# Shared expert, routed experts and final normalisation in one block, with tokens routed in two parts

**Trace summary.** The page is one execution under the profiler, slowest core; times in us unless marked ns, Lnnn a source line. Parts: engine busy times, 40 slices in busy tenths (PEclk is TensorE's granted clock), DMA queues, the critical chain, the costliest instruction groups (busy, mean ns, idle before and its releaser), DMA issues. The chain is left out here.

```text
span 538.6 us, 14412 instructions
## 1 busy us (share of the span) xinstructions
PE 433.5 (80%) x5191; PEld 295.9 (55%) x5191; DVE 374.3 (69%) x857; ACT 307.4 (57%) x546; POOL 323.4 (60%) x433
## 2 busy tenths in 40 slices
PE   5999889999999998899966599916999999994000
PEld 2444435555555554445535589905999999993000
DVE  3558768787878789978223765504899989893195
ACT  1147868787878877567625567703454554541035
POOL 5412677566565766268886778720566666666185
PEclk9999989999999999969997899967999999998555
DMA  3233444545355542422211111129211111100453
GB/s 88 81 99 100 127 129 111 168 110 147 100 159 149 158 124 66 139 68 61 65 36 50 55 53 42 42 80 296 63 47 46 45 44 33 38 27 21 158 203 106
DMA packets 63127, 50.29 MB, mean 93 GB/s; under 512 B 7354, under 2 KB 54596, under 8 KB 63060
## 3 DMA queue, kind: packets, MB, share of 16 engines
q1 hardware_dynamic: 58516, 40.91, 27.0%
q0 software_dynamic: 4544, 8.47, 4.9%
HBM read 24.96 MB, written 22.95 MB: 89 GB/s over the span
## 5 line engine op out<-in xcount | busy, mean ns | idle before, releaser
L554 DVE TENSOR_REDUCE row_max<-s_ps 128x2 f32<-128x512 f32 x256 | 164.9, 683 | 47.1 <-PE s_ps L712 44.5
L413 ACT ACTIVATE probs<-ring_ps 128x1024 f32<-128x1024 f32 x128 | 130.8, 1023 | 57.5 <-PE ring_ps L730 57.4
L1653 POOL DMA_INDIRECT results<-gated,dest x78 | 78.7, 1010 | 64.2 <-DVE gated L1754 51.1
L1725 ACT ACTIVATE hid_r<-h_ps_r,bias 128x256 f32<-128x256 f32 x156 | 61.2, 475 | 75.2 <-PE h_ps_r L1390 75.2
L712 PE MATMUL s_ps<-qk_stack 24*128 24x256 f16 x512 | 86.4, 275 | 10.5 <-DVE row_max L554 5.3
L730 PE MATMUL ring_ps<-qk_stack 26*128 26x256 f16 x512 | 86.1, 276 | 0.0
L1357 POOL DMA_INDIRECT slots<-rows,slot_at x64 | 70.5, 1102 | 20.8 <-issue 17.8
L712 PEld LDWEIGHTS s_ps<-qk_stack 24*128 24x128 f16 x512 | 34.2, 93 | 68.2 <-issue 29.0
L748 PE MATMUL av_ps<-probs,v_aug 128*32 128x256 f32 x1024 | 71.0, 396 | 0.0
L1402 PE MATMUL y_ps_r<-w,hid_r 128*128 x312 | 58.2, 220 | 0.0
L1403 PE MATMUL y_ps_r<-w,hid_r 128*128 x312 | 58.0, 219 | 0.0
(11 more groups left out here) (208 smaller groups left out, 1033.8 us busy)
## 6 DMA issues: line engine op xcount, KB each, us to landing
qk_stack<-qk_rows SPq DMA_DIRECT2D x64, 96.0 KB
slots<-empty_row SPq DMA_DIRECT2D x13, 390.0 KB, 5.0
qk_rows<-qk_parts SPq DMA_DIRECT2D x16, 256.0 KB, 2.6
experts<-results SPq DMA_DIRECT2D x8, 512.0 KB, 6.9
rows_in<-slots SPq DMA_DIRECT2D x3, 1040.0 KB, 10.9
w_stage<-in_w_fc SPq DMA_DIRECT2D x9, 256.0 KB, 3.2
w_stage<-in_w_proj SPq DMA_DIRECT2D x9, 256.0 KB, 3.8
x_t<-in_x_t SPq DMA_DIRECT2D x16, 128.0 KB, 2.1
```

The source lines that it names most:

```text
L413: nc.scalar.activation(probs[:, n % PROBS], ring(key), ACT.Exp, scale=SCORE_SCALE).then_inc(ring_emptied, 1)
L554: nc.vector.tensor_reduce(row_max[:, h], s1_ps[:, h % 2], AX_X, ALU.max, negate=True).then_inc(max_done, 1)
L1653: nc.gpsimd.indirect_dma_start(out=a["results"][:, :], out_offset=bass.IndirectOffsetOnAxis(ap=dest[:, t.buf, half:half + 1], axis=0), in_ ...
L1725: act_ = nc.scalar.activation(hid[:, t.buf % 2, cols], h_ps[:, t.buf % 2, cols], ACT.Gelu_apprx_tanh, scale=1.0 / UNIT, bias=bias[:, t.buf ...
```

**Starting point.**

| what | us |
| --- | --- |
| median of 3 runs (547.49 to 755.07) | 550.89 |
| the profiled execution's own time | 540.4 |
| its span | 538.6 |
| first instruction of the shared expert | 285.8 |
| last send of a token tile, start | 352.8 |
| first and last read of slots, issue | 359.4, 368.7 |
| last send of a result tile, start | 495.7 |
| first read of results, issue | 504.8 |

**Computes.**

```python
# x: [16, 256, 128], 4096 tokens of 128; 16 heads of 8; 8 experts, 2 chosen per token, hidden width 512
x = layernorm(x + attention(x))
shared = gelu(x @ Wfc_s + bfc_s) @ Wproj_s + bproj_s
probs = softmax(x @ Wr)
topk_p, topk_i = top_k(probs, 2)
topk_p = topk_p / sum(topk_p, axis=-1, keepdims=True)
gate = zeros((4096, 8)).at[arange(4096)[:, None], topk_i].add(topk_p)
routed = zeros_like(x)
for e in range(8):
    h = gelu(x @ Wfc[e] + bfc[e]) @ Wproj[e] + bproj[e]
    routed = routed + h * gate[:, e:e + 1]
return layernorm(x + shared + routed)
```

**Change tried.** The three stages behind attention become one block, `share_route_and_normalise`. Tokens are split into tiles 0 to 23 and 24 to 31. Each part has slots of its own, 55 and 23 tiles of 128 (78 tiles, as before), and each slot tile belongs to one expert. Tiles 16 to 23 are routed in attention's last steps, and 14 sends are made inside attention. Before the experts start, the 48 sends of the first part are made; the 16 of the second are made between the first results' sends. The shared expert's first layer takes four token tiles at once (512 columns) and one of four hidden chunks at a time, and its bias goes into the activation instead of a matmul. The routed experts take 128 slots at a time. The weighting by the gate moves from VectorE to ScalarE, and the expert biases are copied ahead, during the shared expert. The results of the first part are read back after its last send, summed in front of tiles 60 to 70, and their first four groups' moments are taken on VectorE beside tiles 71 to 77. ScalarE normalises after its last tile.

```diff
-SHARES = ((0, 16), (16, 32))
-PICK_STEP, COUNT_STEP, PLACE_STEP = 13, 14, 15
+SHARES = ((0, 16), (16, 24), (24, 32))
+STATE_OF = (0, 1, 3)
+SPLIT_AT_TILE = 24
+PICK_STEP, COUNT_STEP, PLACE_STEP, DRAIN_STEP = 13, 14, 15, 17
 TURNED_EARLY = 7
-PLACED = {15: (0, 3), 16: (2, 3), 17: (2, 3), 18: (2, 2)}
+PLACED = {15: (0, 2), 16: (1, 2), 17: (2, 3), 18: (2, 2)}
 WEIGHT_ORDER = (8, 0, 1, 2, 3, 4, 5, 6, 7)
-CAST_AT = (3, 4, 5, 7, 9, 11, 12, 13, 15)
-SPLIT_AT = (4, 5, 6, 8, 10, 12, 13, 14, 16)
-LOAD_AT = (2, 3, 4, 6, 8, 10, 11, 12, 14)
+CAST_AT = (4, 5, 7, 9, 11, 12, 13, 14, 15)
+SPLIT_AT = (5, 6, 8, 10, 12, 13, 14, 15, 16)
+LOAD_AT = (3, 4, 6, 8, 10, 11, 12, 13, 14)
...
@@ -596,6 +603,9 @@
 
             def step(t):
                 now, last, gone = Batch(t - 1), Batch(t - 3), Batch(t - 4)
+                if t == DRAIN_STEP:
+                    logits_taken(1)
+                    router.pick(1, 0)
...
                     router.place(0, 1)
+                if t == DRAIN_STEP:
+                    router.pick(1, 1)
+                if t == DRAIN_STEP + 1:
+                    router.gate(1)
+                    router.place(1, 0)
...
-FIRST_TILES = 48
-BLOCK = 2 * P
-SLOT_BLOCKS = TOP * TOKENS // BLOCK + EXPERTS - 1
-SLOT_TILES = 2 * SLOT_BLOCKS
+FIRST_TILES = 42
+BLOCK = P
+FIRST_SLOTS = TOP * SPLIT_AT_TILE + EXPERTS - 1
+SLOT_TILES = FIRST_SLOTS + TOP * (TOKEN_TILES - SPLIT_AT_TILE) + EXPERTS - 1
+FIRST_GROUPS = SPLIT_AT_TILE // GROUP
...
-              .then_inc(a["rows_placed"], 16)
+              .then_inc(a["rows_placed"][int(tile >= SPLIT_AT_TILE)], 16)
...
+        UNITS = GROUPS * CHUNKS
+        FC_LAG, PROJ_LAG = 1, 3
+        RING = 20
+        FIRST, EARLY, LOAD = 2, 8, 16
+        LATE_SENDS = TOP * (TOKEN_TILES - SPLIT_AT_TILE)
+        SUM_AT = {60 + 2 * g: g for g in range(FIRST_GROUPS)}
+        ROOT_AT = {64 + 2 * g: g for g in range(FIRST_GROUPS)}
+        MOMENTS_AT = {71 + 2 * g: g for g in range(4)}
+        SHIFT_AT = {76 + g: g for g in range(3)}
...
+            sp.wait_ge(a["rows_placed"][0], 16 * TOP * SPLIT_AT_TILE)
+            load_slots(0, FIRST, first_loaded)
+            load_slots(FIRST, EARLY, early_loaded)
+            for lo in range(EARLY, FIRST_SLOTS, LOAD):
+                load_slots(lo, min(lo + LOAD, FIRST_SLOTS), rest_loaded)
+            sp.wait_ge(a["rows_placed"][1], 16 * LATE_SENDS)
+            load_slots(FIRST_SLOTS, SLOT_TILES, late_loaded)
+            for buf in range(RING):
+                sp.wait_ge(sent[buf], 16 * times_sent(buf, FIRST_SLOTS))
+            for g in range(FIRST_GROUPS):
+                load_results(g)
+            for g in range(4):
+                write_out(g)
+            for buf in range(RING):
+                sp.wait_ge(sent[buf], 16 * times_sent(buf, SLOT_TILES))
+            for g in range(FIRST_GROUPS, GROUPS):
+                load_results(g)
+            for g in range(4, GROUPS):
+                write_out(g)
+            sp.wait_ge(out_written, 16 * GROUPS)
...
+            placer.send(TOP * SPLIT_AT_TILE - sum(map(sum, PLACED.values())))
+            for n in range(SLOT_TILES):
+                if n in SUM_AT:
+                    sum_experts(SUM_AT[n])
+                if n in ROOT_AT:
+                    invert_root(ROOT_AT[n])
+                send_result(n)
+                if n < LATE_SENDS:
+                    placer.send(1)
+            for g in range(FIRST_GROUPS, GROUPS):
+                sum_experts(g)
+            for g in range(FIRST_GROUPS, GROUPS):
+                invert_root(g)
...
+            def shared_fc(g, c):
+
+                i, tiles = g * CHUNKS + c, slice(g * GROUP, (g + 1) * GROUP)
+                lo, hi = FC + c * P, FC + (c + 1) * P
+                if i >= 4:
+                    pe.wait_ge(activated, i - 3)
+                nc.tensor.matmul(h_ps[:, i % 4], w16[:, 0, SHARED, lo:hi], x16[:, tiles, 0], start=True, stop=False)
+                nc.tensor.matmul(h_ps[:, i % 4], w16[:, 0, SHARED, lo:hi], x16[:, tiles, 1], start=False, stop=False)
+                nc.tensor.matmul(h_ps[:, i % 4], w16[:, 1, SHARED, lo:hi], x16[:, tiles, 0], start=False, stop=True)\
+                  .then_inc(hidden_ready, 1)
+
+            def shared_proj(j):
+
+                g, k, to = j // GROUP, j % GROUP, y_ps[:, j % 2, 0:D]
+                pe.wait_ge(hidden_low, CHUNKS * (g + 1))
+                if j >= 2:
+                    pe.wait_ge(added, j - 1)
+                nc.tensor.matmul(to, pick[:, 0, 0:P], b16[:, SHARED, 0:D], start=True, stop=False)
+                for c in range(CHUNKS):
+                    high, low = (hid16[:, (g * CHUNKS + c) % 8, part, k * P:(k + 1) * P] for part in range(2))
+                    lo, hi = PROJ + c * D, PROJ + (c + 1) * D
+                    nc.tensor.matmul(to, high, w16[:, 0, SHARED, lo:hi], start=False, stop=False)
+                    nc.tensor.matmul(to, high, w16[:, 1, SHARED, lo:hi], start=False, stop=False)
+                    mm = nc.tensor.matmul(to, low, w16[:, 0, SHARED, lo:hi], start=False, stop=(c == CHUNKS - 1))
+                mm.then_inc(projected, 1)
...
+                i, e = UNITS + n, table[n]
+                pe.wait_ge(slots_taken, n + 1)
+                pe.wait_ge(activated, i - 3)
+                for c in range(CHUNKS):
+                    lo, hi = FC + c * P, FC + (c + 1) * P
+                    to = h_ps[:, i % 4, c * P:(c + 1) * P]
+                    nc.tensor.matmul(to, one_of(w16[:, 0], e, lo, hi), rows16[:, n % 4, 0], start=True, stop=False)
+                    nc.tensor.matmul(to, one_of(w16[:, 0], e, lo, hi), rows16[:, n % 4, 1], start=False, stop=False)
+                    mm = nc.tensor.matmul(to, one_of(w16[:, 1], e, lo, hi), rows16[:, n % 4, 0], start=False, stop=True)
+                mm.then_inc(hidden_ready, 1)
...
+            turn_rows(nc, pe, a, turned16, LAST_GROUP).then_inc(rows_turned, 1)
+            pe.wait_ge(a["weights_low"], 2 * ALL + 2)
+            for c in range(CHUNKS):
+                shared_fc(0, c)
+            pe.wait_ge(turned_taken, 1)
+            group_logits(nc, pe, a, logit_ps, LAST_GROUP).then_inc(logits_ready, 1)
+            for g in range(1, GROUPS):
+                for c in range(CHUNKS):
+                    shared_fc(g, c)
+                    shared_proj((g - 1) * GROUP + c)
+                if g == 1:
                     pe.wait_ge(logits_taken, 1)
                     share_counts(nc, pe, a, LAST_SHARE, ahead_ps, total_ps).then_inc(counts_ready, 1)
-                if n >= LAG:
-                    proj(n - LAG)
-
-            pe.wait_ge(a["weights_low"], 2 * ALL + 2)
-            fc(0)
-            turn_rows(nc, pe, a, turned16, LAST_GROUP).then_inc(rows_turned, 1)
-            for n in range(1, TOKEN_TILES + LAG):
-                step(n)
+            for k in range(GROUP):
+                shared_proj(LAST_GROUP * GROUP + k)
+            pe.wait_ge(counts_taken, 1)
+            pe.wait_ge(table_made, 1)
+            for n in range(SLOT_TILES + PROJ_LAG):
+                if n % 4 == 0 and n < SLOT_TILES:
+                    load_experts(n // 4)
+                if n < SLOT_TILES:
+                    turn(n)
+                if 0 <= n - FC_LAG < SLOT_TILES:
+                    fc(n - FC_LAG)
+                if 0 <= n - PROJ_LAG < SLOT_TILES:
+                    proj(n - PROJ_LAG)
...
+            def shared_unit(i):
+                act.wait_ge(hidden_ready, i + 1)
+                if i >= 4:
+                    act.wait_ge(hidden_low, i - 3)
+                nc.scalar.activation(hid[:, i % 4], h_ps[:, i % 4], ACT.Gelu_apprx_tanh, scale=1.0 / UNIT,
+                                     bias=b_units[:, SHARED, i % CHUNKS:i % CHUNKS + 1]).then_inc(activated, 1)
+                if i >= 8:
+                    act.wait_ge(projected, GROUP * (i // CHUNKS - 1))
+                act.wait_ge(activated, i + 1)
+                nc.scalar.activation(hid16[:, i % 8, 0], hid[:, i % 4], ACT.Copy, scale=X_UNIT).then_inc(hidden_high, 1)
+
+            def unit(n):
+                i = UNITS + n
+                act.wait_ge(hidden_ready, i + 1)
+                act.wait_ge(hidden_low, i - 3)
+                act.wait_ge(biases_made, n + 1)
+                for c in range(CHUNKS):
+                    cols = slice(c * P, (c + 1) * P)
+                    mm = nc.scalar.activation(hid[:, i % 4, cols], h_ps[:, i % 4, cols], ACT.Gelu_apprx_tanh, scale=1.0 / UNIT,
+                                              bias=bias[:, n, c:c + 1])
+                mm.then_inc(activated, 1)
+
+            def weigh(n):
+                act.wait_ge(projected, TOKEN_TILES + n + 1)
+                if n >= RING:
+                    act.wait_ge(sent[n % RING], 16 * (n // RING))
+                nc.scalar.activation(gated[:, n % RING], y_ps[:, n % 2, 0:D], ACT.Copy, scale=rows_in[:, n, GATE:GATE + 1])\
+                  .then_inc(gated_made, 1)
+
+            def normalise(g):
```

(155 more changed lines are left out.)

504 lines of the change are left out of this document (129 added, 375 removed).

**After the run.** The edit cost 11.4% of the run time.

The changed kernel takes 605.85 us (median of 10 runs, 600.29 to 613.81) against 549.19 us for the kernel before; the ratio is 1.114, with a 95% interval of 1.106 to 1.122.

The account below looks back on a forecast made before the run. It took TensorE to bound the shared expert and ScalarE the routed experts. Terms -28 +12 +5 +3 -21 make -29 us, with up to 12 more if ScalarE keeps TensorE's pace; put at -36: 513 us, range 499 to 529.

Parts of the forecast that it names:

- A slot tile at 1.65 us: TensorE keeps its 1.5 us, and ScalarE sets the pace.: Routed experts: 1.65 us a tile, 129 us for 78 tiles instead of 117, so 12 us lost.
- ScalarE as the limit.: Routed experts: four 128-column activations at an estimated 0.30 us pitch plus row weighting, about 0.4, make 1.65 us a tile.
- The forecast's own way to a slower kernel: Activations not shorter, 2.0 us a tile, routing holding attention's drain 10 us: experts 156 us, about 553 total; slower 0.03.
- An earlier start of the tiles, 28 us, less 3 for the routing in attention's drain.: Behind attention: waiting for only 48 sends, tiles start near 348 us instead of 376; eight tiles' routing costs 3 us.
- I had 7 us less for it: Shared expert: 32 bias matmuls of 512 columns removed, 0.22 us each, 7 us, counted within the 28 gained.
- Four groups' moments beside the last tiles, 5 us lost.: Experts' end: four groups' moments, about 2 us each on VectorE, fall between the last seven tiles; 5 us lost.
- A tail 21 us shorter.: Behind the last send: two groups to read, sum and normalise instead of eight, 24 us in place of 45.
- ScalarE keeps TensorE's pace: Routed experts: up to 12 us more gained if so; the forecast went from -29 to -36 us.

**Why the prediction was wrong.**

I forecast 513 us, faster; it is 605.85 us. (The forecast's 36 us off the 550.89 us of the table would give 515; the 2 us don't matter.) A slot tile below is 128 slots of one expert, and 78 of them make up the routed experts. By parts:

- **A slot tile at 1.65 us: TensorE keeps its 1.5 us, and ScalarE sets the pace.** This step failed, and it is the whole of the loss against the kernel before. A tile takes 2.59 us, set by TensorE's stream. The forecast took the 55 ns of a 128-column matmul from the kernel before and held that the same columns take the same time. The matmuls themselves do: with the expert of each tile fixed at build, they stand 56 ns apart and a tile takes 1.72 us. What the forecast left out are the register instructions that work out weight addresses from the expert's number: one block of 256 slots needed 17 for 42 matmuls, one tile of 128 needs 17 for 27, so their number doubles to 1326. With the experts fixed the changed kernel took 547.41 us instead of 607.65; with nine of the 17 gone, and all table reads kept, 567.31 us. **The main cause of the slowdown is these instructions (with the 20 reads of the expert table, against 11) in TensorE's own stream: without them the changed kernel takes 60 us less, of the 62 us by which it is slower than the kernel before on the same chip (607.65 and 545.47).** In the kernel before they were nearly hidden: with its experts fixed it took 0.999 of its time (0.993 to 1.005).
- **ScalarE as the limit.** That the tile with fixed experts, 1.72 us, comes out near the forecast 1.65 is in part luck. ScalarE's own work was as small as forecast (four activations in 1.14 us and a weighting of 0.39), but it was busy for only 24.1 of 30 us and waited for TensorE; TensorE, ScalarE and VectorE waited for each other in a ring. The forecast's own way to a slower kernel, activations that don't get shorter and a tile of 2.0 us (553 us in all), isn't what happened either.
- **Why the address instructions were easy to miss.** The view of groups and the waits count no register instruction as busy, and a matmul that comes late because its address does has no releaser. But signs were there. The code tells of them: every matmul's weights go through the helper that slices by a run-time number. And the trace of the kernel before has 128-column matmuls with addresses due that stand 0.12 us apart instead of 0.056, 16 times in 30 blocks. The Trainium skill, in "Advanced Engine Details and Errata", section "Sequencer Loop", says that an engine instruction is pushed into a queue and a control instruction is executed by the sequencer itself. If a register instruction counts as the latter, the traces agree: in the kernel before, the distance grows only some matmuls after addresses begin to be due, and in the changed one it is long at every chunk. The 56 ns between matmuls without them, at a granted clock of 1.00, agree with the 55.6 ns that "TensorE: Matmul & The Clock Gate" of the Trainium skill states for 128 columns at full clock in the section "Wait — 56ns, not 53.3ns?".
- **An earlier start of the tiles, 28 us, less 3 for the routing in attention's drain.** About 10 us too much. The gap between the shared expert and the first tile is gone (TensorE's first transposes start at 357.1 us, as the last shared tile is added, instead of 11 us after it), and attention's end is not later. The first result is sent 14.8 us earlier (11 to 19 in five executions), 25 net were forecast. What is missing went in the shared expert: I had 7 us less for it and it took 8 us more, as TensorE waited 16.8 us for VectorE at the groups' ends. That is read from the waits and not isolated by a run.
- **Four groups' moments beside the last tiles, 5 us lost.** Too small. With fixed experts, 36 us pass from the first group's moments at tile 71 (482.3 us) to the last send (518.8), in which the seven tiles would take 12; with all of the normalisation taken out from beside the experts the stretch of sends is 24.8 us shorter (132.5 against 157.3), and 15.9 us shorter with routed experts (198.0 against 213.9). GpSimd's sends stand behind roots that wait for VectorE's moments, and VectorE's adds are held up by GpSimd.
- **A tail 21 us shorter.** Right: 22.4 us instead of 42.9 behind the last send. But it was paid for by the step above: with the overlap removed and the tail at 36.5 us, the kernel took 604.35 us, the same within the intervals.

By the spans the forecast missed 99 us (36 us less was forecast, 538.6 to 602.0 is 63 more), and the parts add up to it. The forecast gave the experts 17 us more; they took 98.7. Of the 82 us between, 57 are the address instructions and table reads (213.9 against 157.3 us from first to last send), 20 the overlap (24.8 instead of 5), and 5 the tile of 1.72 instead of 1.65. Another 10 us are missing at the start, and 7 us were taken off in the hope that ScalarE keeps TensorE's pace, which no run bore out.

**What to carry to other kernels.**

When a tile is made smaller, count what an engine's stream holds per tile besides the work: run-time addresses, table reads and waits don't shrink with it, and in this kernel matmuls of 128 columns, 56 ns apart, left no time for them. Let one run-time address serve as many columns as it can, and use it again before the next one is worked out. A distance between matmuls that grows with no releaser named is a sign of such instructions, even where it is rare and costs nothing yet; one build with the run-time numbers fixed tells what they cost.

Work put beside another stage is free only if no engine that the stage needs has to wait in order for it: a result's send behind a root that waits for another engine's moments isn't.

**What the runs showed of the hardware.**

A register instruction for an address cost TensorE 57 ns among 128-column matmuls by the kernels' times and 73 ns by the length of a tile (both from taking away nine in a tile); the distances within a hidden chunk give 42 ns (0.25 us instead of 0.168, for two). In the stream of the kernel before, with 256-column matmuls between, taking away all 663 shortened a block of 42 matmuls from 3.01 to 2.96 us, 3 ns each.

VectorE's add of two 128x512 fp32 tiles takes 0.68 us when GpSimd is idle as it starts, 2.07 us when GpSimd adds at the same time, and 6.58 us in the run with the sums, roots and moments taken out from beside the experts. VectorE and GpSimd of that run:

```profile
565.79 6.58 DVE L1766 TENSOR_TENSOR x_all<-x_all,rows 128x512 f32<-128x512 f32 x1 [5.00 <-POOL rows L1512]
572.40 0.87 DVE L1769 BATCH_NORM_STATS2 stats<-x_all 128x6 f32<-128x128 f32 x4
573.31 0.38 DVE L1772 BATCH_NORM_AGGREGATE mean_var<-stats 128x2 f32<-128x6 f32 x4
573.73 0.17 DVE L1774 TENSOR_SCALAR var_eps<-mean_var 128x4 f32<-128x4 f32 x1
573.80 0.68 DVE L1766 TENSOR_TENSOR x_all<-x_all,rows 128x512 f32<-128x512 f32 x1
```
```profile
563.48 0.98 POOL L1506 DMA_INDIRECT results<-gated,rows_in  x1 [0.31 <-issue]
564.46 7.35 POOL L1512 TENSOR_TENSOR rows<-rows 128x512 f32<-128x512 f32 x6
```

The add starts while GpSimd works through six sums back to back (564.46 to 571.81) and ends 0.56 us after them: as if it had stood still until the last was done. The next one takes 0.68 us. The add of 2.07 us, in the changed kernel, stood beside a single sum of GpSimd (548.71 to 550.02 us):

```profile
548.51 2.07 DVE L1764 TENSOR_TENSOR x_all<-x_all,rows 128x512 f32<-128x512 f32 x1
```

It too ends 0.56 us after the sum, although by its record it starts first; the trace doesn't show why GpSimd had the turn. "SBUF — State Buffer" of the Trainium skill, in the section "SBUF: two separate sides", tells of a port pair that is locked for a whole instruction between GpSimd and a VectorE instruction with two SBUF inputs; the run with the six sums agrees with such a lock, and shows besides that VectorE got no turn between GpSimd's six.
